# Constants built in six pieces, three weight casts on ScalarE, and another order of batches 0 and 1

### What does this kernel compute?

```python
def _L0_gnn_ref(x, mask, ...):
    xc = transpose(x)
    h = relu(bn1(conv1d(xc, conv1_w, pad=0)))          # 1 tap
    h = bn2(conv1d(h, conv2_w, pad=8))                 # 17 taps
    x_conv = transpose(relu(h + xc))
    s = x @ w_se.T + b_se
    dist = sq[:, :, None] + sq[:, None, :] - 2.0 * einsum('bnd,bmd->bnm', s, s)
    A = exp(-dist) * mask
    msg = relu(x @ w_msg.T + b_msg)
    x_nmp = einsum('bnm,bmd->bnd', A, msg)
    gi = concatenate([x_conv, x_nmp], -1) @ w_ih.T + b_ih
    gh = x @ w_hh.T + b_hh
    r, z = sigmoid(gi_r + gh_r), sigmoid(gi_z + gh_z)
    return (1 - z) * tanh(gi_n + r * gh_n) + z * x

x = x + _L0_gnn_ref(_layernorm(x), adj, ...)
x = x + _L0_ffn_ref(_layernorm(x), ...)                # 30 steps
x = x + _L1_gnn_ref(_layernorm(x), adj, ...)
x = x + _L1_ffn_ref(_layernorm(x), ...)                # reads below, above, pick, to_head, centre, w_q ...
```

### What does the change do?

GpSimd's block of constants is cut in six: the weights are zeroed in loop step 1, the masks zeroed in step 2, four masks and two of the eight `pick` selects made in step 3, three more selects in step 4, the last three in step 5, and `to_head` and `centre` made in step 6. ScalarE casts the upper parts of `w2`'s second half, of the rest of `w1` and of `w3`; VectorE keeps the subtractions. On all engines the order within batches 0 and 1 is another, and the loops over steps start at 2. TensorE convolves 12 of batch 0's 17 taps before it turns batch 1 and the last 5 behind it, ahead of its first messages. VectorE's `bring_in` is cut in `cut_h1` and `stack`.

```diff
@@ GpSimd
-def build_constants(pool, c, zeroed, masks):
+def zero_weights(pool, c, zeroed):
     for n in ("w_q", "w_kv", "w_gate", "w_fc"):
         pool.memset(c[n][:, :, :], 0.0).then_inc(zeroed, 1)
+def zero_masks(pool, c, masks):
...
+def select_masks(pool, c, masks):
...
-    for k in range(2 * H):
+def select_pick(pool, c, masks, places):
+    for k in places:
...
+def centring(pool, c, masks):
...
             for b in range(1, 4):
                 own_norm.root(pool, b)
-            build_constants(pool, c, zeroed, masks)
...
                     update(n - 1)
                     next_norm.root(pool, n - 1)
+                if n == 1:
+                    zero_weights(pool, c, zeroed)
+                if n == 2:
+                    zero_masks(pool, c, masks)
+                if n == 3:
+                    select_masks(pool, c, masks)
+                    select_pick(pool, c, masks, range(0, 2))
+                if n == 4:
+                    select_pick(pool, c, masks, range(2, 5))
+                if n == 5:
+                    select_pick(pool, c, masks, range(5, 2 * H))
+                if n == 6:
+                    centring(pool, c, masks)
@@ ScalarE
+            def cast(loaded, whole, upper, done):
+                act.wait_ge(loaded, 16)
+                act.activation(upper, whole, ACT.Copy).then_inc(done, 1)
             keep_xT(0, 0)
             bring_in(0, 0)
+            cast(w2_loaded[1], w2[:, W2_HALVES[1]], w2u[:, W2_HALVES[1]], w2_cast)
+            cast(w1_loaded[1], w1[:, W1_REST], w1u[:, W1_REST], w1_cast)
             move_parts()
+            keep_xT(1, 1)
+            cast(w3_loaded, w3[:, :], w3u[:, :], w3_cast)
             messages(0, 0)
             keep_gate_bias()
+            convolved(0)
             keep_adj(0)
-            keep_xT(1, 1)
             distances(0, 0)
-            for n in range(1, B):
-                if n > 1:
-                    keep_xT(n, n % 2)
+            bring_in(1, 1)
+            messages(1, 1)
+            keep_adj(1)
+            passed(0)
+            gates(0)
+            candidate(0)
+            fill_gates(1)
+            distances(1, 1)
+            for n in range(2, B):
+                keep_xT(n, n % 2)
@@ VectorE
+            def rest_weights(cast, w, u, r, done):
+                dve.wait_ge(cast, 1)
+                dve.tensor_tensor(r, w, u.bitcast(F32), ALU.subtract).then_inc(done, 1)
...
-            bring_in(0, 0)
+            cut_h1(0, 0)
+            own_stats(1)
+            half = W2_HALVES[1]
+            rest_weights(w2_cast, w2[:, half], w2u[:, half], w2r[:, half], w2_cut)
             biases()
-            own_stats(1)
             normalise(1)
-            cut_weights(3, w1_loaded[1], w1[:, W1_REST], w1u[:, W1_REST], w1r[:, W1_REST], w1_cut)
-            half = W2_HALVES[1]
-            cut_weights(4, w2_loaded[1], w2[:, half], w2u[:, half], w2r[:, half], w2_cut)
+            rest_weights(w1_cast, w1[:, W1_REST], w1u[:, W1_REST], w1r[:, W1_REST], w1_cut)
+            stack(0, 0)
             cut_input(1, 1)
+            rest_weights(w3_cast, w3[:, :], w3u[:, :], w3r[:, :], w3_cut)
+            convolved(0, 0)
+            weigh(0, 0)
             own_stats(2)
-            weigh(0, 0)
-            for n in range(1, B):
+            cut_h1(1, 1)
+            passed(0, 0)
+            normalise(2)
+            stack(1, 1)
+            own_stats(3)
+            own_stats(4)
+            candidate(0, 0)
+            weigh(1, 1)
+            for n in range(2, B):
                 step(n)
@@ TensorE
-            early(9)
+            early(10)
             turn(0, 0)
             early(2)
             bring_in(0, 0)
-            early(8)
+            early(9)
             convolve(0, 0, range(0, PAD))
+            convolve(0, 0, range(PAD, PAD + 4))
+            turn(1, 1)
+            convolve(0, 0, range(PAD + 4, TAPS))
             messages(0, 0)
             first_bias()
             turn_adj(0, 0)
-            turn(1, 1)
             distances(0, 0)
-            convolve(0, 0, range(PAD, TAPS))
             bring_in(1, 1)
             turn_adj(1, 1)
             messages(1, 1)
+            gates(0, 0)
             distances(1, 1)
-            gates(0, 0)
```

More of the change, by code:

```diff
@@ L136, in build_constants @@
     pool.memset(c["to_row"][:, :, :], 0.0).then_inc(masks, 1)
+def select_masks(pool, c, masks):
+    head_row, below, above = c["head_row"], c["below"], c["above"]
     pool.wait_ge(masks, 7)
@@ L149, in build_constants @@
                        pattern=[[-1, E], [1, HD]], channel_multiplier=0).then_inc(masks, 1)
-    for k in range(2 * H):
+def select_pick(pool, c, masks, places):
+    pick = c["pick"]
+    for k in places:
         h, n = divmod(k, 2)
@@ L272, in gated_conv @@
             "cols_loaded", "rows_loaded", "later_loaded"))
+        w2_cast, w1_cast, w3_cast = sem("w2_cast"), sem("w1_cast"), sem("w3_cast")
         w_half, w1_cut, w2_cut, w3_cut = sem("w_half"), sem("w1_cut"), sem("w2_cut"), sem("w3_cut")
@@ L542, in cut_input, with cut_h1 @@
                 cut(dve, xT[:, q, :], xTu[:, q, :], xTr[:, q, :], (s["xT_half"], b + 1), s["xT_cut"])
-            def bring_in(b, q):
+            def cut_h1(b, q):
                 dve.wait_ge(s["h1_ready"], b + 1)
@@ L549, in bring_in, with stack @@
                     s["h1_cut"])
+            def stack(b, q):
                 dve.wait_ge(s["dist_kept"], b + 1)
@@ L613, in step @@
                 b, q = n - 1, (n - 1) % 2
-                if n > 1:
-                    cut_input(n, n % 2)
+                cut_input(n, n % 2)
                 if n == NEXT_WEIGHTS - 1:
@@ L628, in step @@
                     next_norm.shift(dve, b - 2)
[L629 to L632, removed]
+                cut_h1(n, n % 2)
+                stack(n, n % 2)
                 if inside(b):
@@ L683, in turn @@
             def turn(b, q):
-                after(pe, s["msg_ready"], b)
+                if b == 1:
+                    pe.wait_ge(s["xT_ready"], 1)
+                else:
+                    after(pe, s["msg_ready"], b)
                 pe.wait_ge(s["xn_ready"], b + 1)
@@ L733, in messages @@
                 if b == 0:
+                    pe.wait_ge(s["xT_ready"], 2)
                     pe.wait_ge(parts_moved, 16 * 3)
                     pe.wait_ge(w1_cut, 2)
+                if b == 1:
+                    pe.wait_ge(s["msg_ready"], 1)
                 pe.matmul(p_xT[:, N:2 * N].rearrange("p (j d) -> p j d", j=J), c["ones3"][0:3, :],
```

### What does the profiler show before the change?

The page is one execution under the profiler, slowest core; times in us unless marked ns, Lnnn a source line. Parts: engine busy times, 40 slices in busy tenths (PEclk is TensorE's granted clock), DMA queues, the critical chain, the costliest instruction groups (busy, mean ns, idle before and its releaser), DMA issues. The chain is left out here.

```text
span 629.7 us, 13500 instructions; the slowest of 8 cores (619.9 to 629.7 us)
## 1 busy us (share of the span) xinstructions
PE 586.8 (93%) x4604; PEld 419.8 (67%) x4604; DVE 479.5 (76%) x1558; ACT 385.9 (61%) x1027; POOL 358.8 (57%) x612
## 2 busy tenths in 40 slices
PE   7767999997899999999999999997999999999995
PEld 4656998896677777777777777764665546655663
DVE  6485566669799999999999999994777575573354
ACT  2313444445698988899888898854764386434321
POOL 3174221125699999999999999981596530011242
PEclk9768999998999999999999999998997599999989
DMA  8110001000000000000000000000000000000000
GB/s 210 43 43 20 18 1 34 1 1 1 2 1 2 2 2 1 3 1 1 1 1 2 2 2 1 2 2 0 1 3 1 1 2 3 3 2 1 3 8 25
DMA packets 8859, 7.08 MB, mean 11 GB/s; under 512 B 2649, under 2 KB 8282, under 8 KB 8794
## 3 DMA queue, kind: packets, MB, share of 16 engines
q1 hardware_dynamic: 8466, 6.18, 3.8%
q10 hardware_dynamic: 328, 0.05, 0.0%
HBM read 5.70 MB, written 0.52 MB: 10 GB/s over the span
## 5 line engine op out<-in xcount | busy, mean ns | idle before, releaser
L952 POOL TENSOR_TENSOR r_scale<-r_spread,minus_half 128x2 f32<-128x2 f32 x240 | 169.2, 705 | 30.9 <-DVE r_spread L1072 18.8
L61 DVE BATCH_NORM_STATS2 r_bn<-r_h 128x6 f32<-128x256 f32 x240 | 103.6, 432 | 8.6 <-ACT r_h L1015 2.4
L1015 ACT ACTIVATE r_h<-r_h 128x256 f32<-128x256 f32 x240 | 98.8, 412 | 0.0
L958 POOL TENSOR_SCALAR r_h<-r_h,r_scale 128x128 f32<-128x128 f32 x210 | 79.5, 378 | 0.0
L1054 DVE TENSOR_SCALAR r_h<-r_h,r_scale 128x128 f32<-128x128 f32 x240 | 73.2, 305 | 1.6 <-POOL r_scale L952 1.6
L995 PE MATMUL c_gate<-ffn_w,r_hT 128*128 128x128 f32 x384 | 68.3, 300 | 0.0
L995 PEld LDWEIGHTS c_gate<-ffn_w,r_hT 128*128 128x128 f32 x384 | 50.0, 190 | 11.5
L1072 DVE TENSOR_SCALAR r_spread<-r_bn 128x2 f32<-128x2 f32 x240 | 51.2, 214 | 0.1
L84 POOL TENSOR_TENSOR rstd<-var,minus_half 128x2 f32<-128x2 f32 x24 | 18.3, 764 | 55.0 <-DVE var L78 55.0
L1011 ACT ACTIVATE r_t<-c_gate 128x256 f32<-128x256 f32 x92 | 35.4, 385 | 11.3 <-PE c_gate L995 4.6
L2665 POOL TENSOR_TENSOR t_u_rstd<-t_u_var,minus_half 128x8 f32<-128x8 f32 x4 | 6.6, 1642 | 60.4 <-DVE t_u_var L2383 60.4
(11 more groups left out here) (419 smaller groups left out, 1530.8 us busy)
## 6 DMA issues: line engine op xcount, KB each, us to landing
g_adj<-in_adj SPq DMA_DIRECT2D x8, 256.0 KB, 3.6
x<-in_x SPq DMA_DIRECT2D x8, 128.0 KB, 6.4
g_w<-in_conv SPq DMA_DIRECT2D x1, 576.0 KB, 9.6
g_w<-in_conv SPq DMA_DIRECT2D x1, 512.0 KB, 7.0
out<-x SPq DMA_DIRECT2D x4, 128.0 KB, 1.8
g_w<-in_wih SPq DMA_DIRECT2D x1, 384.0 KB, 9.5
w_late<-in_w_late SPq DMA_DIRECT2D x1, 322.0 KB
g_w<-in_w_first SPq DMA_DIRECT2D x1, 256.0 KB, 8.0
```

What stands on the lines that cost most here:

```text
L61: return dve.bn_stats(six, two_tiles.rearrange("p t d -> p d t"))
L952: pool.tensor_tensor(scale[:, g, :], spread[:, g, :], c["minus_half"][:, 0:TG], ALU.pow)\
L958: pool.tensor_scalar(h[:, g, a, :], h[:, g, a, :], scale[:, g, a:a + 1], 1.0, ALU.mult, ALU.mult)\
L1015: act.activation(h[:, g, :, :], h[:, g, :, :], ACT.Silu).then_inc(silu_done, 1)
```

### How fast was the old version?

| | before |
|---|---|
| median of 3 runs | 627.09 us |
| the profiled execution, its own time | 631.44 us |
| its span on the slowest core (core 7) | 629.7 us |
| spans of the 8 cores | 619.9 to 629.7 us |
| TensorE busy | 586.8 us (93%) |
| VectorE busy | 479.5 us (76%) |
| ScalarE busy | 385.9 us (61%) |
| GpSimd busy | 358.8 us (57%) |

### What was predicted before the run?

TensorE was taken to bound the batches where the change acts. Idle time, reduced clock and the long second interval made 19.3 us; less about 3 us staying and 2 to 3 us returning, 14 us: 613 us, range 606 to 620 us.

### Faster or slower?

Change in run time: -2.3%.

The kernel takes 612.45 us (median of 4 runs, 610.4 to 613.24) against 627.04 us before (4 runs, 625.77 to 627.35). The ratio is 0.9766, with a 95% interval of 0.9739 to 0.9793: 14.6 us are gone.

What follows compares the result with a forecast made beforehand.

Steps and rivals of the forecast that it cites:

- The head was the place to look: Up to the second gate activation: idle time, reduced clock and a long second interval, together 19.3 us, 14 us of it gained.
- its idle time: TensorE idle in the head, counted from 20 to 50 us: 5.3 + 1.45 us as a bound on the gain.
- its reduced clock: TensorE's granted clock of 0.66, 0.68 and 0.80 from 20 to 50 us, costing 6.6 us as a bound.
- the excess of the second interval: From first to second gate activation: 19.53 us, 5.9 us over the even pace, counted as a bound on the gain.
- about 3 us of the excess would stay: In the head: about 3 us remain because VectorE's chain of splits for batches 0 and 1 is still serial.
- GpSimd's block was the first thing to blame: Constants built from 35.4 to 51.7 us slow VectorE's cast to 4.50 us and hold back the first difference.
- the late difference: The first difference, held back by GpSimd's block of constants, for which VectorE stands idle 3.64 us.
- even pace: Once batches run evenly, one takes 13.62 us from one gate activation to the next, with TensorE as the bound.
- 2 to 3 us would come back as stalls beside the long memsets of batches 1 and 2: New stalls of 2 to 3 us, as the long memsets now run beside VectorE in batches 1 and 2.
- The rival for a slower end: Memsets and selects hold VectorE in batches 1 to 6, 2 to 3 us each, 16 us: 629 us; slower: chance 0.03.

### Why was the prediction right, and where a term was not?

**The main cause of the outcome.** The kernel is 14.6 us faster (627.04 to 612.45 us) because TensorE stands idle less, and is no longer slowed, over the first two batches. A batch's gate activation on ScalarE marks how far it has come; the head is the time up to the first of them. On core 7, TensorE's idle time up to the last gate activation of the first layer is 9.5 us shorter (20.8 to 11.3 us), and the same matmuls take it 6.35 us less (129.22 to 122.87 us), mostly because its granted clock, 0.66 to 0.80 from 20 to 50 us before, is 1.00 there after. The head gives 15.9 us (44.73 to 28.85 us) and the interval to the second gate activation 4.3 us (19.53 to 15.21 us); 4.3 us are given back in later batches. Batch 0's convolution now ends at 18.8 instead of 28.1 us, as its last nine taps no longer stand behind a step that waits 2.69 us for a DMA, and VectorE takes up its result 1.5 instead of 6.5 us after that. The two traces show these waits and their end; no kernel with a part of the change alone was run, so the shares of the new order, of the casts on ScalarE and of the cut block are not shown.

**The head was the place to look: it held, but its idle time was put too low.** The prediction added TensorE's idle time (6.75 us) and its reduced clock (6.6 us) between 20 and 50 us to the excess of the second interval (5.9 us), 19.3 us in all, and expected 3 us of it to stay. The traces show 15.88 + 4.32 = 20.2 us gained, 3.9 us more than the 16.3 that were left. The idle time in the head went down by 8.5 us (12.14 to 3.61 us), not 6.75: a sum that starts at 20 us leaves out the wait of 2.69 us for the DMA, which ended at 19.20 us, and it counts a wait of 0.78 us near 49 us twice, as that lies in the second interval. TensorE's busy time in the head went down by 7.35 us (32.59 to 25.24 us), most of it the clock, near the 6.6 us; that the whole layer shows only 6.35 us less is because batch 4 took 1.54 us more at a reduced clock. The reckoning works because up to 64 us the clock fell only after TensorE had stood idle: on core 7 to 0.51 in the stretch 20 to 23 us, and to 0.50 in 34 to 36 and in 58 to 60 us, behind waits of 2.69, 2.27 and 3.48 us. The Trainium skill ties TensorE's clock to its recent activity in the same way (TensorE: Matmul & The Clock Gate, "Part 1: The HAM clock gate (the "warmup" mystery)"); both traces agree with that, with 0.68 in a stretch where TensorE was busy 4.70 of 10 us.

**That about 3 us of the excess would stay: near.** 2.5 us stay: 0.9 us of idle time between 13.3 us and the first gate activation, where TensorE is busy 14.62 of 15.55 us, and 1.6 us in the second interval, 15.21 us against an even pace of 13.62. The reason given, VectorE's serial chain of splits for batches 0 and 1, is seen only in part: TensorE waits 0.44 and 0.47 us for VectorE's splits in the second interval.

**That GpSimd's block was the first thing to blame: right for the second interval, not for most of the head.** The prediction named the block first, for the cast of 4.50 us and the late difference. But batch 0 was 14.2 us late already when the block began: the step behind its convolution ran at 34.60 us before the change and at 20.36 us after it, and the block's first memset was at 35.41 us. Behind that step the block did hold the old order back, with TensorE idle 3.58 us for the slow cast; but the new order puts other work there, so that the stretch up to the gate activation is only 1.6 us shorter. In the second interval VectorE had stood idle 3.64 us for the first difference, and TensorE 3.48 us behind it. The block could not have stayed whole in the new order without a price: behind GpSimd's roots, which end at about 31 us there, its 16 us would have held the first difference; that is argued from the trace and was not tried.

**That 2 to 3 us would come back as stalls beside the long memsets of batches 1 and 2: the place was wrong, the sum too small.** 4.3 us came back. Beside the memsets of step 1 no vector instruction took longer; beside those of step 2 one cast took 0.68 us instead of 0.29, where the same cast had taken 4.50 us beside the block, and TensorE did not wait for it: the interval there is 0.22 us longer, with 0.08 us of idle time instead of 0.07. What cost was GpSimd's selects in loop steps 3, 4 and 5, in intervals that are 0.68, 2.41 and 0.88 us longer: they stretched the three vector instructions that feed the distance matmul from 1.44 to 2.30 us (in step 4), and TensorE waited. In step 4 the wait of 1.83 us was followed on four of the eight cores by a clock at 0.83, which cost another 1.6 us; the four cores with the same idle time and the full clock show it, with an interval of 16.4 against 18.0 us.

**The rival for a slower end.** It had the pieces cost 2 to 3 us in each of six steps, 16 us together. The mechanism is there, but only one step cost as much, at 2.41 us, and the steps together cost 4.3 us. In steps 3 and 5 TensorE waited 0.67 us each for the splits that the distance matmul reads, in step 4 1.83 us, and in steps 1, 2 and 6 it did not wait for VectorE beside the pieces.

**The sum.** 19.3 - 3 - 2.5 made 14 and 613 us; the terms that were seen are 20.2 - 4.3 = 15.9 us in the first layer on core 7. The gain of the first two batches was put 3.9 us too low and what comes back 1.8 us too low; the two partly cancel, so that the total fits better than its parts is partly luck. The measured time gains 1.5 us less than the first layer does (14.6 against 16.1 us in the median of the cores), and why stays open. The profiled execution before is no guide to that rest: on core 7 its clock was 0.90 in 100 us of the late stages, where the kernel after had 0.98 in a like stretch, and no code of those stages was changed.

### What carries over to other kernels?

At the head of a pipeline, ask of each engine's fixed list what TensorE could do while the others prepare: here 17 taps of convolution, whose inputs were split early, did more in front of a step that waits for a DMA than behind it. An idle stretch of TensorE can be paid twice, once as the wait and again in the clock after it, so add busy time times the missing share of the clock to the waits, and begin the sum before the first wait, not where the clock is already low. Work that is moved into the shadow of other engines is better set down where VectorE has no splits that TensorE is about to read; that follows from the wait in step 4, and another place for the selects was not tried.

### What did the runs show of the hardware?

Memsets and selects on GpSimd do not hold up the same instructions of VectorE. A cast of 128x256 that began beside a row of memsets took 4.50 us, almost to their end, where it takes 0.29 us alone. The two-input instructions with both inputs in SBUF were not slowed by memsets, but were by selects, which read what they write. Selects slowed casts too: in the kernel before, a cast of 128x256 took 0.66 us beside them, at 47.94 us. VectorE beside the memsets of step 2, core 7 of the kernel after:

```profile
51.34 0.48 DVE L606 SCALAR_TENSOR_TENSOR g_dist_r<-g_dist_u,g_rest,g_dist 64x256 fp32r<-64x256 f32 x1
51.74 0.96 DVE L609 SCALAR_TENSOR_TENSOR g_dist_l<-g_dist_u,g_rest,g_dist 32x256 fp32r<-32x256 f32 x2
...
54.09 0.68 DVE L215 CAST g_convTu<-g_convT 128x256 fp32r<-128x256 f32 x1 [0.58 <-ACT g_convT L471]
```

and GpSimd there:

```profile
51.12 0.59 POOL L135 MEMSET below<- 128x512 bf16 x1
51.65 0.52 POOL L136 MEMSET above<- 128x512 bf16 x1
52.11 0.31 POOL L137 MEMSET top<- 128x256 bf16 x1
52.37 1.80 POOL L138 MEMSET pick<- 128x2048 bf16 x1
54.11 0.51 POOL L139 MEMSET to_head<- 16x512 f32 x1
54.58 0.34 POOL L140 MEMSET to_row<- 128x128 f32 x1
```

The two-input instructions take 0.48 and 0.96 us here, as they do alone, and 0.67 and 1.63 us beside the selects. The Trainium skill states the same split (SBUF — State Buffer, "Who interferes with whom"): a VectorE instruction with two SBUF inputs contends with a GpSimd instruction that reads SBUF, not with one that only writes it, and a cast in a two-port mode contends with any. The trace agrees, with these durations. Where the same page lets the loser wait until the other's instruction is over, the cast before took 4.2 us more than alone while ten memsets ran one after the other, of which the longest took 1.81 us. The cast beside the memsets of step 2 took only 0.39 us more; why the two differ is not shown.

The same idle time of TensorE did not have the same effect on every core. Beside a wait of 1.8 us in step 4 the granted clock fell to 0.83 over 10 us on four cores and stayed at 1.00 on the other four, with TensorE busy 8.17 to 8.20 us of those 10 us on all of them. In the kernel before, both core 7 and core 1 have the wait of 3.48 us in the second interval; the clock is 0.88 and 0.95 in the two stretches of 10 us from 50 to 70 us on core 7 and 1.00 in both on core 1. That interval is 19.53 us on core 7 and 17.57 us on core 1, which also lacks a wait of 0.78 us there.
